# The 68 mixer steps of a one-core kernel as straight code in place of engine loops

### What is the reference?

```python
h = _layernorm(x) * (1 + ca) + sa                      # ca, sa, ga: one row per batch
xn = h * rsqrt(mean(h * h) + EPS) * norm_w
z, xBC, dt = split(einsum('bld,ed->ble', xn, in_proj_w))   # 1024, 1280 and 16 channels
xBC = silu(causal_conv4(xBC) + conv_b)
dt = softplus(dt + dt_bias)
y = _ssd(xh * dt, dt * A, Bm, Cm) + D * xh              # in chunks of 128 tokens, a state carried on
y = rmsnorm(y * silu(z)) * gnorm_w
x = x + ga * (h + einsum('bld,ed->ble', y, out_proj_w))
h = _layernorm(x) * (1 + cb) + sb                      # then the router, top 8 of 64 experts
x = x + gb * moe(h)
```

### Which lines change?

The helper that calls each engine's step now calls it 68 times with plain numbers. The loads between steps on SyncE stand at the same steps.

```diff
@@ -459,17 +459,9 @@
             def one(s):
                 step(*(v if 0 <= v < NCH else None for v in (s + 2, s + 1, s, s - 1, s - 2)), s % 2,
                      s + 1 if 0 <= s + 1 < NSET else None)
-            for s in range(-2, 2):
-                one(s)
-            cuts = [2, *between, NCH - 4]
-            for a, b in zip(cuts, cuts[1:]):
-                if a in between:
-                    between[a]()
-                with eng.Fori(a, b - 1, 2) as s:
-                    for p in range(2):
-                        v = s + p
-                        step(v + 2, v + 1, v, v - 1, v - 2, p, v + 1)
-            for s in range(NCH - 4, NCH + 2):
+            for s in range(-2, NCH + 2):
+                if s in between:
+                    between[s]()
                 one(s)
 
         def part_of(t, i):
```

### What did one profiled run look like?

How to read it: one execution, slowest core, us unless ns; L and a number is a source line. 1 busy time by engine, 2 the same in 40 slices (tenths; PEclk the granted TensorE clock), 3 DMA queues, 4 the chain that set the end, 5 groups by cost and what they waited for, 6 DMA issues and landing times. The chain is left out here.

```text
span 6647.6 us, 115164 instructions
## 1 busy us (share of the span) xinstructions
PE 5827.6 (88%) x28797; PEld 4395.7 (66%) x28798; DVE 3962.2 (60%) x10033; ACT 2731.6 (41%) x5780; POOL 3636.9 (55%) x2980
## 2 busy tenths in 40 slices
PE   2878888888878888888877999999999999999999
PEld 1555555555555555555545888888888888888777
DVE  1878887887877878778873444444344444444345
ACT  1544444454544444445432333333333333333322
POOL 0455555555555555555564555555555555555567
PEclk8889898998889989899988999999999999999999
DMA  9333233333333332333236787787777777887677
GB/s 345 107 116 107 101 102 118 117 106 101 102 114 116 110 101 100 103 115 116 101 106 160 193 228 190 177 229 173 191 189 174 192 154 169 234 211 192 110 256 256
DMA packets 338087, 1027.13 MB, mean 155 GB/s; under 512 B 55060, under 2 KB 59412, under 8 KB 337124
## 3 DMA queue, kind: packets, MB, share of 16 engines
q1 hardware_dynamic: 175512, 669.44, 28.9%
q0 software_dynamic: 145568, 321.56, 24.5%
q10 hardware_dynamic: 16816, 34.37, 1.4%
HBM read 580.45 MB, written 444.74 MB: 154 GB/s over the span
## 5 line engine op out<-in xcount | busy, mean ns | idle before, releaser
L1332 POOL DMA_INDIRECT acc_dram<-y_e,ids x576 | 907.2, 1575 | 1116.0 <-ACT y_e L1405 688.8
L1213 PE MATMUL bank<-w_hi,x_hi 128*128 (+1 forms) x2560 | 1058.0, 413 | 0.0
L1213 PE MATMUL bank<-w_hi,x_lo 128*128 (+1 forms) x2560 | 1002.9, 392 | 0.0
L1213 PE MATMUL bank<-w_lo,x_hi 128*128 (+1 forms) x2560 | 1001.8, 391 | 0.0
L946 DVE SCALAR_TENSOR_TENSOR acc<-raw,conv_w,acc 128x128 f32<-128x128 f32 x1920 | 804.6, 492 | 48.8 <-ACT acc L673 46.7
L778 PE MATMUL bank<-xn_t,w_in 128*128 128x128 f32 x5120 | 645.9, 292 | 214.0 <-ACT xn_t L652 214.0
L778 PEld LDWEIGHTS bank<-xn_t,w_in 128*128 128x128 f32 x5120 | 633.7, 207 | 229.4 <-ACT xn_t L652 229.4
L610 POOL DMA_INDIRECT list_dram<-tok_id,pos x512 | 615.2, 1202 | 155.5 <-issue 154.5
L1423 DVE TENSOR_TENSOR h_lo<-bank,h_hi 128x256 fp32r<-128x256 f32 x576 | 243.8, 423 | 763.9 <-ACT h_hi L1394 763.6
L1405 ACT ACTIVATE y_e<-bank,xg_e 128x512 f32<-128x512 f32 x576 | 396.0, 688 | 693.2 <-PE bank L1213 693.2
L1324 POOL DMA_INDIRECT xg_e<-h_dram,ids x576 | 571.5, 992 | 195.2 <-issue 174.6
(11 more groups left out here) (248 smaller groups left out, 10901.1 us busy)
## 6 DMA issues: line engine op xcount, KB each, us to landing
hi_dram<-w_hi_m SPq DMA_DIRECT2D x130, 768.0 KB, 3.3
lo_dram<-w_raw SPq DMA_DIRECT2D x130, 768.0 KB, 6.2
w_hi<-hi_dram SPq DMA_DIRECT2D x130, 768.0 KB, 7.3
w_lo<-lo_dram SPq DMA_DIRECT2D x130, 768.0 KB, 10.3
w_raw<-in_w_experts_dram SPq DMA_DIRECT2D x128, 768.0 KB
acc_dram<-zeros ACTq DMA_DIRECT2D x2, 16640.0 KB, 102.1
acc_c<-acc_dram SPq DMA_DIRECT2D x128, 256.0 KB, 3.4
h_dram<-h SPq DMA_DIRECT2D x64, 288.0 KB, 3.8
```

The lines of the kernel that those rows point to most:

```text
L1213: last = nc.tensor.matmul(acc, a, b, start=(i == 0), stop=(i == len(terms) - 1))
L1332: pool.indirect_dma_start(acc_dram[r % NACC], bass.IndirectOffsetOnAxis(ap=ids[:, r:r + 1], axis=0), y[:, r % YSLOTS, :], None, compute_op ...
```

### What were the times without the change?

| | us |
|---|---|
| median of 3 runs | 6647.73 (6642.66 to 6648.07) |
| profiled execution, its own time | 6649.34 |
| span of its profile | 6647.6 |
| PE busy | 5827.6 (88%) |
| DVE busy | 3962.2 (60%) |
| POOL busy | 3636.9 (55%) |
| ACT busy | 2731.6 (41%) |

### What did the forecast say?

The prediction took the chunk steps as a chain through all five engines, read from VectorE's last multiply of y. Between 158 us of stalls and 192 us over 58 steps it took 175 off 6647.7: 6473 us, between 6422 and 6518.

### Did it help?

Run time went down by 3.6%.

| | before, us | after, us |
|---|---|---|
| median of 4 runs | 6647.90 (6642.66 to 6648.12) | 6410.09 (6405.93 to 6412.97) |
| profiled execution, its own time | 6649.34 | 6412.97 |
| span of its profile | 6647.6 | 6411.1 |

The kernel became faster: the ratio is 0.9644, with a 95% interval of 0.9627 to 0.9660, and the medians are 237.8 us apart.

The account below looks back on a forecast made before the run.

Parts of the forecast that it names:

- That VectorE's idle time goes: Before VectorE's first operation of each new loop iteration: 28 idle times, 168.9 us together, vanish with the jumps back.
- That straight code is fetched in time: In steps already written out the idle time is missing at much the same DMA traffic; interval across the exit 47.97 us.
- The rival: Straight code is not fetched ahead, VectorE or TensorE starves in each of 58 steps: 6817 us; chance of slower 0.05.
- The price of an interval with a jump: VectorE's last multiply of y: 54.18 us with the jump against 48.55 us, over 28 stalls 158 us.
- The base: From chunk 2 to chunk 60, 58 steps at 48.55 us each take 2815.9 us, 192 us less than 3008.0.
- the low end of the range: From chunk 2 to chunk 60, 58 steps of 47.97 us each, 226 us less: 6422 us.
- The last step before the forecast: Between 158 and 192 us some stays in batch changes and slow steps, so 175 us is taken off.
- the stalls' share: The 28 stalls at VectorE's jumps back alone give 28 x (54.18 - 48.55) = 158 us.

Follow-up runs that it names:

- e1: Only VectorE's steps written as straight code, the four other engines keeping their loops, against the kernel before: 6417.29 us against 6633.88 us, ratio 0.9674.

### Why the forecast had the cause and missed the size

The main cause of the outcome is VectorE's jump back in the mixer's loop, which made it fetch code again. VectorE stood still before the first operation of an iteration 28 times, 6.03 us on average. With VectorE alone written out and the other engines left in their loops the kernel took 6417.29 us against 6633.88 us; with all engines but VectorE written out it took 6613.22 us. That it is fetching, and neither the jump nor the registers, is shown by moving the unchanged loop: with its first instruction at place 140 the kernel took 6456.03 us and moved 28 packets on the instruction queue; at place 200 it took 6625.71 us and moved 169 (one run each). How much code VectorE holds these runs don't show. In the time from chunk 2 to chunk 60, which fell by 235.7 us in all, the refetching made 188 us: it went from 3008.0 to 2819.9 us when VectorE's loop was kept but its code no longer fetched at the jump.

The forecast was 6473 us, between 6422 and 6518; measured were 6410.09. Step by step:

- That VectorE's idle time goes, 168.9 us: right. None is left in the profile after.
- That straight code is fetched in time: right. It was read from the steps that stood written out before, and the 58 that were a loop behave so too. The rival, a stall in each step and 6817 us, did not come: the instruction queues moved 3.01 MB instead of 1.76 MB, and the 80-matmul group waits about 1.0 us in each step, VectorE's first operation not at all.
- The price of an interval with a jump: the forecast took one, 54.18 us, and from it 5.63 us for each of 28, 158 us. The mean of the 28 was 55.08 us, and they went from 53.48 to 57.64. This is a term that was mis-sized by reading one row for 28 that spread over 4 us: 28 x (55.08 - 48.85) is 174 us. The idle times themselves were 4.7 to 9.1 us long, and the two longest, where the packet of code came about 7 us after the jump, stand in the two longest intervals, 57.51 and 57.64 us. Behind an idle time TensorE's 80 matmuls took 10.53 to 12.09 us in place of 9.20; it had itself been idle for 6.35 us on average, and the granted clock was 0.78 in one such group and 1.00 in the next without it. The matmuls alone are 28 x 1.96 = 55 us, part of which other waits took up. An interval holds this cost too, so the forecast had it in its 5.63 us without naming it.
- The base, "at 48.55 us each": this step failed. The forecast took the intervals without a jump for what a step costs in straight code, so it had no term for what the loop costs in every step. These intervals were 48.85 us on average, and the steps as straight code took 47.80. Over 58 steps the forecast's base is 2815.9 us where 2772.3 were measured, which is 43.6 of the 62.6 us by which the forecast missed (6472.7 from its own sum against 6410.1). The interval of 47.97 us across the loop's exit stood in the same rows as a sample of straight code and was used only for the low end of the range, with the base it should have been.
- The last step before the forecast, "Some of the difference between 158 and 192 us lies in the changes of batch and in slow steps that stay": wrong, and it held 17 of the 192 us back. Next to nothing of it stayed: after the change the 58 intervals go from 47.30 to 48.76 us. Between chunks 2 and 60 the kernel went from 3008.0 to 2772.3 us, and that is even 10 us below 58 steps of 47.97.

That the forecast's 175 us less is almost the 174 us of the stalls' share is luck: it is a middle between 158 and 192, and not a count of the 28 stalls.

Where the last microsecond of each step came from is known in part. With VectorE's loop kept but its code no longer fetched at the jump, all steps took 48.6 us; with VectorE written out and the others in loops 48.0; with all written out 47.8. Over 58 steps these are 2819.9, 2785.0 and 2772.3 us: about 35 us went with VectorE's loop beyond the fetching, and 13 us with the loops of the others. The trace of VectorE has 345 instructions for two steps in the loop, 91 of them register instructions and one the jump, and 254 with none of these in straight code. That they are the 35 us is likely and was not shown by itself.

### What carries over to other kernels?

After each of its 28 jumps back in a loop body of 345 instructions VectorE stood still for 4.56 to 9.01 us here, and from place 140 for 0.24 us on average, so the cost depended on where the loop was loaded. To find such a case, look for an idle time with no releaser before the first operation of an iteration, and compare the instruction queues' packets with the number of iterations. Moving VectorE's loop to a place where it ran free brought 175 us here against the kernel before, and 170 us against the same loop at a bad place; writing out the steps on all engines brought some 48 us more. When a stall that recurs is priced, take the mean over all its occurrences and take it as the difference of whole intervals, which holds what it does to the engine that waits behind it (here 11.16 us in place of 9.20 us for TensorE's 80 matmuls); the base for straight code is a step that is already straight.

### What did the runs show of the hardware?

- A VectorE loop of 345 instructions ran with 12.1 and 10.5 us of idle time before its iterations in all from the places 0 and 140, and with 148.9 us, about 5.3 us at each of 28 jumps, from the place 200. Five packets of about 8 KB on the instruction queue went with each of these jumps.
- In VectorE's straight code of e1 61 packets of 8192 bytes started on q14 between chunks 2 and 60, 38 of 60 distances being 127 or 128 VectorE instructions.
- In the kernel before a TensorE loop of 460 instructions and 418 matmuls went on 0.07 us after each of its jumps.
- Announcing the jump at the top of the loop brought 2.7%, and the instruction packets fell from 168 to 28. An announcement that only made the fetch earlier would have left their number. How it came about is open, and the place of the loop may have changed with it.
- TensorE did 80 small matmuls in 9.20 us at a granted clock of 1.00, and in 11.16 us on average after 6.35 us without work.
- 68 steps of straight code on five engines were fetched beside a DMA share of 0.2 to 0.4, and in the 58 that had been a loop VectorE's first operation never had to wait for them.
